# Attention scores handed over in halves, a convolution tap by tap, and a last expert in two parts: one change in four places of a hybrid kernel

## Chip, cores and metric

The kernel runs on the 8 cores of one Trainium2 chip. The cores do not exchange data: two cores share a batch element of 1024 tokens, and each delivers 512 of them. The metric is the time of the slowest core in device microseconds.

## What is computed

The reference is a stack of four residual blocks. Cut to what matters:

```
x = x + attn(layernorm(x))        # 16 heads of 8, relu(q k^T) divided by its row sum, then a projection and a layernorm
x = x + ffn(layernorm(x))         # 8 experts, the top 2 by router logits, and 2 shared ones
x = x + ssm(layernorm(x))         # convolution of 4 taps, silu, softplus delta, scan over 16 states, gate
x = x + ffn(layernorm(x))

scan:  h = exp(delta * A) * h + delta * x * B ;  y = sum over n of h * C
ffn:   out = sum over experts of share_e * (silu(x @ proj_e) * (x @ gate_e)) @ down_e
```

All inputs are float32, and the matmuls of the ffn blocks are made of a high and a low part each, so that a product takes three matmuls.

## The kernel before

The work is staged in blocks that follow one another: attention (with the stages of the first ffn chunk woven in), the first ffn over two chunks of 512 tokens, the state space block, and the second ffn over the core's own chunk. Each engine has its own program, written out in order, and waits on counting semaphores. Nothing is scheduled by a planner: tables of numbers (`FIRST_CHUNK`, `AT_DECAY`, `AT_UNIT`, `NEXT`) say at which step a stage is put into an engine's program.

**Attention** (`attention`, L138) has 64 steps m: two halves of queries, four groups of four heads, eight tiles of 128 keys. In a step PE makes the scores of step m + 1 (four matmuls for four heads, in two pairs of two banks each, `score`), then perhaps a task from `misc_tasks`, then the values of step m (four matmuls into four strips of one bank, `values`). The pairs live in a ring of three; `relu(u)` scales and clips a pair of 1024 columns into `w`, and `ON_ACT` says whether ACT or DVE does it. Pair 2m is on ACT and pair 2m + 1 on DVE, except in twelve steps (`ACT_HAS_BOTH`) where DVE has a stage of the first ffn chunk to do, or one step in twelve of the first half. PE waits once for each pair before its bank is written again, and for both pairs before the values. At the end of each eight steps ACT copies the sum out (`o_out`, L292). In step 32 ACT also takes the exponential of A_log (L315), which waits for the last weights that SP loads.

**ffn** (`Experts.run`): for expert s, `gate` (ACT, silu), `hide` (DVE, times the share and times the gate), `high_out` (ACT, cast), the subtraction that gives the low part (POOL, L809), and `down` on PE with three matmuls. Behind the last expert ACT copies the sum, PE turns it, DVE adds it to x, and in the last block SP stores it. Beside the second chunk of the first ffn run the first stages of the state space block (`StateSpace.at`).

**State space** (`StateSpace.run`): 32 units, first 16 for the tokens before the core's own (half 0), then 16 for its own. For the first 16 ACT makes a decay (`decay`, two to a unit, into three PSUM banks), and DVE shrinks the feed to one carried state a channel (L1451). In between, the own tokens are normalised, turned, convolved (`convolve`, 4 taps for each of two channel tiles), passed through silu (`channels_out`, which needs a table load before and after), lowered and raised to delta (`lower`, `raise_z`, `magnitude`, `soften`, `make_delta`). `AT_DECAY` places ACT's stages before the decay of that number, `AT_UNIT` those of DVE and POOL before a unit, and `CONVOLVE_AT` makes PE wait for so many shrunk units. Then come 16 scans on DVE (L1465). Their feeds are made on DVE, on POOL, or on ACT with a turn on PE (`turn_feed`, L1547). POOL multiplies each state by C, and PE sums the parts (L1598). The skip's matmuls (L1586) stand before the sum `SKIP_AT`. Feeds on DVE need a row spread over the partitions by PE (L1504, `SPREAD_AT`).

## Time and profile before

| | us |
|---|---|
| median of 3 runs | 365.95 |
| lowest and highest | 353.06 and 375.09 |
| the profiled execution | 350.26 |
| its span, core 0 | 348.5 |
| busy PE / DVE / ACT / POOL on core 0 | 302.2 / 232.0 / 209.4 / 149.3 |

The profile is of one execution, on its slowest core. "Busy" is the time that an engine spends in instructions; an idle time counts only where the engine is the one that others wait for. In the timeline, a row gives start, duration, engine, line, instruction and shape; in brackets at its end stand the idle time before it and what ended that. Attention lasts until 139, the first ffn until 216, the state space block until 308, and the second ffn until the end.

### The profile page before, as it was taken

How to read it: one execution, taken by the hardware profiler on the slowest of the kernel's cores; microseconds unless marked ns; L12 is line 12 of the kernel's file. 1: busy time of each engine (PE TensorE's matmuls, PEld its weight loads, DVE VectorE, ACT ScalarE, POOL GpSimd, SP SyncE). 2: the span in 40 equal slices, each digit the busy share in tenths (PEclk: the TensorE clock that was granted, in tenths of full speed). 3: DMA queues.
4: the chain of work that ended last, by engine and by line, in shares of the span. 5: the costliest groups of instructions: out<-in, count | busy, mean ns of one | idle time of the engine just before them, and what ended most of it. 6: DMA issues, size and time to landing. Idle time of an engine off the chain costs nothing. (4 is left out here: it accounts for less than half of the span.)

```text
span 348.5 us, 4839 instructions; the slowest of 8 cores (343.3 to 348.5 us)
## 1 busy us (share of the span) xinstructions
PE 302.2 (87%) x1557; PEld 149.9 (43%) x1557; DVE 232.0 (67%) x432; ACT 209.4 (60%) x316; POOL 149.3 (43%) x122
## 2 busy tenths in 40 slices
PE   7999999979889987989988995976648999988993
PEld 3522223222332422756665552323225555455771
DVE  5378586756667555387963238875997997856552
ACT  1367667654678785343444364689859999401651
POOL 4000008972031000194448031896669897410652
PEclk9999999998999999899999996799677999999997
DMA  5043428340000000000000022032302332000001
GB/s 136 0 105 100 100 48 263 84 118 0 2 0 2 0 3 1 2 1 0 0 3 0 0 47 81 36 113 78 145 8 71 103 107 74 2 0 1 0 2 30
DMA packets 15754, 16.27 MB, mean 47 GB/s; under 512 B 4209, under 2 KB 9906, under 8 KB 15730
## 3 DMA queue, kind: packets, MB, share of 16 engines
q1 hardware_dynamic: 15010, 15.31, 15.9%
q10 hardware_dynamic: 720, 0.66, 0.8%
q8 instruction: 13, 0.21, 0.2%
q14 instruction: 11, 0.09, 0.1%
HBM read 11.90 MB, written 0.39 MB: 35 GB/s over the span
## 5 line engine op out<-in xcount | busy, mean ns | idle before, releaser
L285 ACT ACTIVATE att_w<-att_scores 128x1024 f32<-128x1024 f32 x76 | 75.5, 1025 | 30.6 <-PE att_scores L451 30.6
L367 DVE TENSOR_SCALAR att_w<-att_scores 128x1024 f32<-128x1024 f32 x52 | 63.7, 1225 | 35.7 <-PE att_scores L451 35.5
L809 POOL TENSOR_TENSOR ffn_hidden_low<-ffn_hidden,ffn_hidden_high 128x512 fp32r<-128x512 f32 x30 | 38.5, 1290 | 88.8 <-ACT ffn_hidden_high L830 88.7
L465 PE MATMUL att_psO<-att_w,att_v_in 128*32 128x512 f32 x512 | 69.3, 614 | 4.9 <-ACT att_oT L292 2.3
L451 PEld LDWEIGHTS att_scores<-att_q,att_k 32*128 32x128 f32 x256 | 17.5, 183 | 57.8 <-issue 53.8
L451 PE MATMUL att_scores<-att_q,att_k 32*128 32x512 f32 x256 | 38.8, 499 | 3.2 <-ACT att_w L285 2.8
L1332 POOL TENSOR_TENSOR ssm_part<-ssm_state,ssm_c_all 128x1024 f32<-128x1024 f32 x15 | 35.4, 2368 | 6.9 <-DVE ssm_state L1465 6.9
L865 DVE TENSOR_TENSOR ffn_silu<-ffn_silu,ffn_psC 128x512 f32<-128x512 f32 x24 | 16.4, 684 | 25.4 <-PE ffn_psC L918 23.4
L823 ACT ACTIVATE ffn_silu<-ffn_psP 128x512 f32<-128x512 f32 x30 | 18.0, 600 | 24.9 <-PE ffn_psP L690 24.9
L1184 POOL TENSOR_TENSOR ssm_feed<-ssm_dx,ssm_b_all 128x1024 f32<-128x1024 f32 x12 | 28.1, 2365 | 7.0 <-DVE ssm_feed L1451 4.3
L1598 PE MATMUL ssm_psX<-ssm_part,ident 128*128 128x512 f32 x60 | 31.0, 614 | 0.0
L830 ACT CAST ffn_hidden_high<-ffn_hidden 128x512 fp32r<-128x512 f32 x30 | 18.6, 619 | 10.8 <-DVE ffn_hidden L870 9.8
L870 DVE TENSOR_TENSOR ffn_hidden<-ffn_silu,ffn_psG 128x512 f32<-128x512 f32 x30 | 20.5, 686 | 6.0 <-PE ffn_psG L690 4.9
L1394 ACT ACTIVATE ssm_psD<-ssm_suffix,neg_a 128x512 f32<-128x512 f32 x32 | 20.4, 678 | 5.7 <-PEq L742 3.0
L1451 DVE SCALAR_TENSOR_TENSOR ssm_feed<-ssm_psD,ssm_feed 128x512 f32<-128x512 f32 x32 | 20.4, 686 | 4.9 <-ACT ssm_psD L1394 4.5
L1547 PEld LDWEIGHTS ssm_psX<-ident,ssm_scaled 128*128 128x128 f32 x104 | 13.5, 147 | 20.5 <-issue 11.2
L1403 ACT ACTIVATE ssm_scaled<-ssm_dx_turned,ssm_b_columns 128x256 f32<-128x256 f32 x52 | 22.0, 494 | 0.0
L1547 PE MATMUL ssm_psX<-ident,ssm_scaled 128*128 128x128 f32 x104 | 16.4, 285 | 6.0 <-ACT ssm_scaled L1403 6.0
L249 POOL TENSOR_TENSOR xn<-xn,b_out 128x1024 f32<-128x1024 f32 x1 | 2.4, 2377 | 43.5 <-DMA part_rows<-in_part_rows 43.5
L465 PEld LDWEIGHTS att_psO<-att_w,att_v_in 128*32 128x32 f32 x512 | 10.7, 109 | 22.2 <-issue 17.4
L690 PE MATMUL ffn_psP<-ffn_xnT_high,w_high 128*128 128x512 f32 x30 | 15.7, 524 | 4.5 <-DVE ffn_hidden L870 3.2
L1465 DVE TENSOR_TENSOR_SCAN ssm_state<-ssm_suffix,ssm_carry,ssm_psX 128x512 f32<-128x512 f32 x14 | 17.8, 1277 | 2.1 <-PE ssm_psX L1547 1.7
(243 smaller groups left out, 529.2 us busy)
## 6 DMA issues: line engine op xcount, KB each, us to landing
ssm_c_all<-bc_rows SPq DMA_DIRECT2D x16, 256.0 KB, 3.7
ssm_b_all<-bc_rows SPq DMA_DIRECT2D x12, 256.0 KB, 3.9
att_k<-att_two_terms SPq DMA_DIRECT2D x28, 64.0 KB, 2.1
att_q<-att_two_terms SPq DMA_DIRECT2D x28, 64.0 KB, 2.1
w<-in_fc SPq DMA_DIRECT2D x1, 1024.0 KB, 9.5
x<-in_x SPq DMA_DIRECT2D x2, 256.0 KB, 4.1
w<-in_fc SPq DMA_DIRECT2D x1, 512.0 KB, 5.8
conv_w<-in_conv_w SPq DMA_DIRECT2D x1, 512.0 KB
```

Source lines behind the costliest of these rows:

```text
L285: act.activation(w[:, u % W_RING], scores[u % RING][:, :].rearrange("p (h q) -> p h q", h=2), ACT.Relu, scale=SCALE).then_inc(act_relu, 1)
L367: dve.tensor_scalar(w[:, u % W_RING], scores[u % RING][:, :].rearrange("p (h q) -> p h q", h=2), SCALE, 0.0, ALU.mult, ALU.max).then_inc(d ...
L451: mm = pe.matmul(scores[u % RING][:, j * HALF:(j + 1) * HALF], qk["k"][r, g, kt * P:(kt + 1) * P], qk["q"][r, g, halves[half]], start=True ...
L465: mm = pe.matmul(psO[j * STRIP:(j + 1) * STRIP, :], v_in[:, kt, (g * HG + j) * VW:(g * HG + j) * VW + STRIP], w[:, (2 * m + j // 2) % W_RI ...
L809: pool.tensor_tensor(hidden_low[:, n % RING_H], hidden[:, n % RING_H], hidden_high[:, n % RING_H].bitcast(F32), ALU.subtract).then_inc(low ...
L870: dve.tensor_tensor(hidden[:, n % RING_H], silu[:, s % 2], psG[s % 2][:, :], ALU.mult).then_inc(hidden_ready, 1)
L1184: pool.tensor_tensor(self.feed[:, i % SSM_RING], self.dx[:, :, cols], b, ALU.mult).then_inc(self.pool_feed, 1)
L1332: pool.tensor_tensor(part_place(n), state[:, OWN_AT[n] % SSM_RING], c, ALU.mult).then_inc(pool_out, 1)
L1394: act.activation(out, span, ACT.Exp, scale=k.neg_a[:, e, n:n + 1]).then_inc(decay_ready, 1)
L1403: ins = act.mul(scaled[:, place % 2, t], dx_turned[:, t], b_columns[:, t, n:n + 1])
L1547: mm = pe.transpose(psF[e][:, t * P:(t + 1) * P], scaled[:, place % 2, t, e * P:(e + 1) * P], k.ident[:, :])
L1598: mm = pe.matmul(psY[e][:, :], k.ident[:, :], part_place(n)[:, e], start=False, stop=(n == MN - 1))
```

## The change

1. Attention: scores go to ACT and DVE in halves q = 2u + j of 512 columns, each with its own signal and wait. `HALVES_ON_ACT` gives the number of a step's four halves that ACT takes: two, but three in 20 steps, four in 3, one in 3. The values of a head wait for their own half. Stages of the first chunk move by up to two steps. The exponential of A_log comes in step 36.
2. State space: the own convolution runs tap by tap over both channel tiles, with waits of its own. The skip's matmuls stand before the second sum, not the eleventh. Unit 2 and not 3 is fed by DVE, and unit 18 by ACT. Four warm matmuls are gone. Stages of ACT, DVE and POOL are placed anew.
3. The last expert of each ffn block is worked in two parts of 256 columns. In the last block its low part is made on DVE.

```diff
+HALF_SETS = {2: (True, False, True, False), 3: (True, False, True, True), 4: (True, True, True, True), 1: (False, False, True, False)}
+HALVES_ON_ACT = {2: 1, 4: 3, 9: 1, 13: 3, 14: 3, 16: 3, 22: 3, 27: 3, 31: 3, 32: 3, 36: 1, 38: 3, 40: 3, 41: 3, 42: 3,
+                 44: 4, 47: 4, 48: 3, 49: 3, 53: 4, 54: 3, 56: 3, 57: 3, 58: 3, 59: 3, 63: 3}
+            def relu(q):
+                u, j = divmod(q, 2)
+                act.wait_ge(scored, q + 1)
                 if u >= W_RING:
                     act.wait_ge(valued, (u - W_RING) // 2 + 1)
+                act.activation(w[:, u % W_RING, j], scores[u % RING][:, halves[j]], ACT.Relu, scale=SCALE).then_inc(act_relu, 1)
...
-                if m == STEPS // 2:
+                if m == STEPS // 2 + 4:
...
                     for j in range(2):
+                        if u >= RING:
+                            wait_relu(pe, 2 * (u - RING) + j)
                         r = slice((2 * pair + j) * STRIP, (2 * pair + j + 1) * STRIP)
+                        pe.matmul(scores[u % RING][:, halves[j]], qk["k"][r, g, kt * P:(kt + 1) * P],
+                                  qk["q"][r, g, halves[half]], start=True, stop=True).then_inc(scored, 1)
...
-                wait_relu(pe, 2 * m)
-                wait_relu(pe, 2 * m + 1)
                 for j in range(HG):
+                    wait_relu(pe, 4 * m + j)
...
+            def parts_of(c, s):
+
+                if (c, s) == (chunks - 1, NE - 1):
+                    return [(slice(part * HALF // 2, (part + 1) * HALF // 2), part) for part in range(2)]
+                return [(slice(0, HALF), 0)]
...
+                        if LAST_LOW_ON_DVE and c == chunks - 1:
+                            low_out(dve, c, s)
...
-WARM_OWN = 4
+WARM_OWN = 0
...
-FEED_ON_DVE = {0, 1, 3, 7, 11} | {OWN + n for n in (0, 2)}
-FEED_ON_ACT = {OWN + n for n in range(3, MN)}
+FEED_ON_DVE = {0, 1, 2, 7, 11, OWN}
+FEED_ON_ACT = {OWN + n for n in range(2, MN)}
...
-SKIP_AT = 10
+SKIP_AT = 1
...
+AT_DECAY = dict(normalise=2, xT_out=3, channels_out=16, low_out=17, magnitude=20, soften=21, columns=26, dx_out=33)
...
-CONVOLVE_AT = 1, 6
-AT_UNIT = dict(make_delta=14, feed_own=15, store=10, residual=18)
+CONVOLVE_AT = 1, 3, 5, 7
+AT_UNIT = dict(make_delta=11, feed_own=14, store=10, residual=21)
...
+    def convolve_tap(self, pe, h, t, psC):
...
+        for e in range(MT):
+            mm = pe.matmul(psC[e][:, :], self.k.conv_w[:, t, e * P:(e + 1) * P], self.xT[:, h, first:first + HALF], start=(t == 0), stop=(t == MC - 1))
```

How the instructions move is best seen in the engines' orders. PE in attention before, from the end of the first projection on: the values of step 0 (`att_psO`), then the scores of step 2.

```order
L465 MATMUL att_psO<-att_w,att_v_in 32x512 [waits att_dve_relu,att_act_relu,att_v_ready]
L465 MATMUL att_psO<-att_w,att_v_in 32x512 x3
L451 MATMUL att_scores<-att_q,att_k 128x512 [waits att_dve_relu,att_first_split]
L451 MATMUL att_scores<-att_q,att_k 128x512
L451 MATMUL att_scores<-att_q,att_k 128x512 [waits att_act_relu]
L451 MATMUL att_scores<-att_q,att_k 128x512
```

The same place of PE in the changed kernel:

```order
L467 MATMUL att_psO<-att_w,att_v_in 32x512 [waits att_act_relu,att_v_ready]
L467 MATMUL att_psO<-att_w,att_v_in 32x512 [waits att_dve_relu]
L467 MATMUL att_psO<-att_w,att_v_in 32x512 [waits att_act_relu]
L467 MATMUL att_psO<-att_w,att_v_in 32x512 [waits att_dve_relu]
L455 MATMUL att_scores<-att_q,att_k 128x512 [waits att_act_relu,att_first_split]
L455 MATMUL att_scores<-att_q,att_k 128x512 [waits att_dve_relu]
L455 MATMUL att_scores<-att_q,att_k 128x512 [waits att_act_relu]
L455 MATMUL att_scores<-att_q,att_k 128x512 [waits att_dve_relu]
```

Each matmul has its own wait now, and the order of the matmuls is the same.

PE in the state space block before, from the own turn (L1097) to the first sums (L1598). `conv_w` marks the convolution, `low` the spreads and the raise, `w_d_diag` the W_D products, `ssm_scaled` the feeds of ACT.

```order
L1097 MATMUL ssm_psX<-ident,ssm_xr 128x128 x4
L1504 MATMUL ssm_psX<-low,ident 128x512
L1111 MATMUL ssm_psX<-ssm_xT,conv_w 128x512 x8
L1122 MATMUL ssm_psX<-ssm_xs,w_low 96x512 x2
L1143 MATMUL ssm_psX<-low,wd 128x512 x2
L1504 MATMUL ssm_psX<-low,ident 128x512
L1526 MATMUL ssm_psX<-w_low,ssm_xs 128x16 x8
L1573 MATMUL ssm_psX<-ssm_xs,w_d_diag 128x512 x2
L1504 MATMUL ssm_psX<-low,ident 128x512
L1537 MATMUL ssm_psX<-ident,ssm_dx 128x128 x8
L1504 MATMUL ssm_psX<-low,ident 128x512
L1547 MATMUL ssm_psX<-ident,ssm_scaled 128x128 x8
```

The same stretch in the changed kernel, up to the skip's matmuls (`skip_w`):

```order
L1131 MATMUL ssm_psX<-ident,ssm_xr 128x128 x4
L1549 MATMUL ssm_psX<-low,ident 128x512
L1155 MATMUL ssm_psX<-ssm_xT,conv_w 128x512 x8
L1549 MATMUL ssm_psX<-low,ident 128x512
L1167 MATMUL ssm_psX<-ssm_xs,w_low 96x512 x2
...
L1592 MATMUL ssm_psX<-ident,ssm_scaled 128x128 x12
L1643 MATMUL ssm_psX<-ssm_part,ident 128x512
L1592 MATMUL ssm_psX<-ident,ssm_scaled 128x128 x4
L1643 MATMUL ssm_psX<-ssm_part,ident 128x512
L1631 MATMUL ssm_psD<-ssm_xT,skip_w 128x512 x2
L1592 MATMUL ssm_psX<-ident,ssm_scaled 128x128 x4
```

The spread for unit 11 stands before the lowering, the spread for unit 18 is gone, and the skip stands behind the first unit's sums.

ACT around the exponential of A_log (L315, then L318), before and in the changed kernel:

```order
L285 ACTIVATE att_w<-att_scores 128x1024 x8
L292 COPY att_oT<-att_psO 128x512
L315 ACTIVATE neg_a<-a_log 128x32
L285 ACTIVATE att_w<-att_scores 128x1024 x5
```

```order
L289 ACTIVATE att_w<-att_scores 128x512 x19
L295 COPY att_oT<-att_psO 128x512
L289 ACTIVATE att_w<-att_scores 128x512 x7
L318 ACTIVATE neg_a<-a_log 128x32
L289 ACTIVATE att_w<-att_scores 128x512 x2
```

It stood behind the copy of the fourth block's sum, and stands seven halves later.

## Rows read from the trace of the kernel before

**Rows 1.** Spans and granted clock of two cores

```profile
core 0: 348.5 us, clock 0.946
core 1: 343.6 us, clock 0.955
```

**Rows 2.** Timeline of PE, ordinary attention steps: scores, start and duration in us

```profile
62.34 0.50 PE L451 MATMUL att_scores<-att_q,att_k 32*128 32x512 f32 x4
...
63.77 0.69 PE L451 MATMUL att_scores<-att_q,att_k 32*128 32x512 f32 x4
...
65.39 0.51 PE L451 MATMUL att_scores<-att_q,att_k 32*128 32x512 f32 x4
```

**Rows 3.** Timeline of PE around a step with both relus on ACT

```profile
99.45 0.69 PE L451 MATMUL att_scores<-att_q,att_k 32*128 32x512 f32 x4
100.64 1.06 PE L465 MATMUL att_psO<-att_w,att_v_in 128*32 128x512 f32 x8 [0.50 <-ACT att_w L285]
101.64 0.50 PE L451 MATMUL att_scores<-att_q,att_k 32*128 32x512 f32 x4
```

**Rows 4.** Timeline of PE: scores of steps 2, 34 and 62

```profile
21.46 0.51 PE L451 MATMUL att_scores<-att_q,att_k 32*128 32x512 f32 x4
...
75.31 0.50 PE L451 MATMUL att_scores<-att_q,att_k 32*128 32x512 f32 x2
...
131.56 0.51 PE L451 MATMUL att_scores<-att_q,att_k 32*128 32x512 f32 x4
```

**Rows 5.** Timeline of ACT, PE and DVE, steps 32 to 36

```profile
76.39 0.23 ACT L315 ACTIVATE neg_a<-a_log 128x32 f32<-128x32 f32 x1 [2.18 <-DMA keep<-in_keep]
...
77.58 0.49 PE L451 MATMUL att_scores<-att_q,att_k 32*128 32x512 f32 x2 [1.78 <-ACT att_w L285]
...
82.58 0.51 PE L451 MATMUL att_scores<-att_q,att_k 32*128 32x512 f32 x4
...
83.12 1.02 ACT L285 ACTIVATE att_w<-att_scores 128x1024 f32<-128x1024 f32 x1 [0.80 <-PE att_scores L451]
83.16 1.23 DVE L367 TENSOR_SCALAR att_w<-att_scores 128x1024 f32<-128x1024 f32 x1 [0.59 <-PE att_scores L451]
```

**Rows 6.** Stretch: us, busy PE, PEld, DVE, ACT, POOL, then the granted clock

```profile
78.60:82.00 3.40, 3.40 (x17) 0.68 (x20) 2.03 (x5) 0.71 (x1) 1.84 (x4) 0.50 0.00 0
```

**Rows 7.** Timeline of DVE, state space block: the two longest waits

```profile
236.87 0.69 DVE L1451 SCALAR_TENSOR_TENSOR ssm_feed<-ssm_psD,ssm_feed 128x512 f32<-128x512 f32 x1 [3.55 <-ACT ssm_psD L1394]
...
240.44 1.22 DVE L1314 TENSOR_TENSOR ssm_feed<-ssm_dx,ssm_psX 128x1024 f32<-128x1024 f32 x1 [1.10 <-PE ssm_psX L1504]
```

**Rows 8.** Timeline of all engines, the scans: skip, wait behind it, last feed and unit

```profile
290.40 1.88 PE L1586 MATMUL ssm_psD<-ssm_xT,skip_w 128*128 128x512 f32 x4
...
292.85 2.58 DVE L1465 TENSOR_TENSOR_SCAN ssm_state<-ssm_suffix,ssm_carry,ssm_psX 128x512 f32<-128x512 f32 x2 [1.74 <-PE ssm_psX L1547]
...
294.47 1.69 ACT L1403 ACTIVATE ssm_scaled<-ssm_dx_turned,ssm_b_columns 128x256 f32<-128x256 f32 x4
...
298.04 1.28 DVE L1465 TENSOR_TENSOR_SCAN ssm_state<-ssm_suffix,ssm_carry,ssm_psX 128x512 f32<-128x512 f32 x1
```

**Rows 9.** Timeline, second ffn: 256 columns on DVE, and the last expert

```profile
316.10 0.42 DVE L639 TENSOR_TENSOR ffn_above<-ffn_logit 128x256 f32<-128x256 f32 x1
...
339.69 0.69 DVE L865 TENSOR_TENSOR ffn_silu<-ffn_silu,ffn_psC 128x512 f32<-128x512 f32 x1 [0.92 <-PE ffn_psC L918]
...
341.83 1.27 POOL L809 TENSOR_TENSOR ffn_hidden_low<-ffn_hidden,ffn_hidden_high 128x512 fp32r<-128x512 f32 x1 [1.03 <-ACT ffn_hidden_high L830]
...
343.69 0.59 ACT L842 COPY ffn_oT<-ffn_psO 128x512 f32<-128x512 f32 x1 [1.94 <-PE ffn_psO L928]
...
345.03 0.69 DVE L879 TENSOR_TENSOR x<-x,ffn_psY 128x512 f32<-128x512 f32 x1 [3.92 <-PE ffn_psY L936]
```

**Rows 10.** Groups by line and shape: count, busy us, mean ns of one, idle before

```profile
L285 ACT ACTIVATE att_w<-att_scores 128x1024 f32<-128x1024 f32 x76 | 75.5, 1025 | 30.6 <-PE att_scores L451 30.6
L367 DVE TENSOR_SCALAR att_w<-att_scores 128x1024 f32<-128x1024 f32 x52 | 63.7, 1225 | 35.7 <-PE att_scores L451 35.5
```

More of the change, by code:

```diff
@@ L307, in _ @@
             for m in range(STEPS + 1):
-                for u in (2 * m, 2 * m + 1):
-                    if u < PAIRS and ON_ACT[u]:
-                        relu(u)
+                for q in range(4 * m, 4 * m + 4):
+                    if q < 2 * PAIRS and ON_ACT[q]:
+                        relu(q)
                 if m and m % TB == 0:
                     o_out(m // TB - 1)
-                if m == STEPS // 2:
+                if m == STEPS // 2 + 4:
                     act.wait_ge(k.ssm_weights_loaded, k.ssm_weights_total)
@@ L385, in _ @@
             for m in range(STEPS + 1):
-                for u in (2 * m, 2 * m + 1):
-                    if u < PAIRS and not ON_ACT[u]:
-                        relu(u)
+                for q in range(4 * m, 4 * m + 4):
+                    if q < 2 * PAIRS and not ON_ACT[q]:
+                        relu(q)
                 kind, *what = tasks.get(m - 1, ("",))
@@ L787, in _ @@
                 def _(sp):
[L788 to L792 removed]
+                    stores = [(c, cols, more) for c in range(chunks) for cols, more in parts_of(c, NE - 1)]
+                    for c, cols, more in stores:
+                        sp.wait_ge(o_added, c + 1 + more)
+                        dst = out[c * HALF + cols.start:c * HALF + cols.stop].rearrange("(t p) d -> p t d", p=P)
+                        sp.dma_start(dst, self.chunk(k.x, c)[:, cols.start // P:cols.stop // P]).then_inc(k.stored, 16)
+                    sp.wait_ge(k.stored, len(stores) * 16)
             if beside is not None:
@@ L797, in _, with low_signal, low_out @@
                     beside.at(sp, "sp", 0)
+            LAST_LOW_ON_DVE = out is not None
+            def low_signal(c, s, more):
+                if LAST_LOW_ON_DVE and (c, s) == (chunks - 1, NE - 1):
+                    return hidden_ready, chunks * NE + len(parts_of(c, s)) + more
+                return low_ready, c * NE + s + 1 + more
+            def low_out(eng, c, s):
+                n = c * NE + s
+                for cols, more in parts_of(c, s):
+                    eng.wait_ge(high_ready, n + 1 + more)
+                    eng.tensor_tensor(hidden_low[:, n % RING_H, cols], hidden[:, n % RING_H, cols], hidden_high[:, n % RING_H, cols].bitcast(F32),
+                                      ALU.subtract).then_inc(low_signal(c, s, more)[0], 1)
             @block.gpsimd
@@ L806, in body @@
                 def body(c, s):
[L807 to L810 removed]
+                    if not LAST_LOW_ON_DVE or (c, s) != (chunks - 1, NE - 1):
+                        low_out(pool, c, s)
                     if beside and c == chunks - 1:
@@ L934, in turn_out @@
                         pe.wait_ge(o_added, c)
-                    for j in range(CT):
-                        mm = pe.transpose(out_place(c)[:, j * P:(j + 1) * P], oT[:, j * P:(j + 1) * P], k.ident[:, :])
-                    mm.then_inc(o_turned, 1)
+                    for cols, more in parts_of(c, NE - 1):
+                        pe.wait_ge(o_copied, c + 1 + more)
+                        for j in range(cols.start // P, cols.stop // P):
+                            mm = pe.transpose(out_place(c, more)[:, j * P:(j + 1) * P], oT[:, j * P:(j + 1) * P], k.ident[:, :])
+                        mm.then_inc(o_turned, 1)
                 def warm(products):
@@ L1011 @@
 OWN_SPREADS = [n for n in range(MN) if FEED_BY[OWN + n] == "dve"]
-AT_DECAY = dict(normalise=3, xT_out=5, channels_out=15, low_out=16, magnitude=19, soften=21, columns=22, dx_out=34)
-SPREAD_AT = ("first", "first", "turn", "convolve") + ("last",) * (len(EARLY_SPREADS) - 4)
-CONVOLVE_AT = 1, 6
-AT_UNIT = dict(make_delta=14, feed_own=15, store=10, residual=18)
+AT_DECAY = dict(normalise=2, xT_out=3, channels_out=16, low_out=17, magnitude=20, soften=21, columns=26, dx_out=33)
+SPREAD_AT = ("first", "first", "turn", "convolve", "lower")
+CONVOLVE_AT = 1, 3, 5, 7
+AT_UNIT = dict(make_delta=11, feed_own=14, store=10, residual=21)
 class StateSpace:
@@ L1557, in _ @@
                 early_spreads("convolve")
-                for e in range(MT):
-                    pe.wait_ge(walked, CONVOLVE_AT[e] * MT)
-                    self.convolve(pe, own, e, psC[e])
+                for t in range(MC):
+                    pe.wait_ge(walked, CONVOLVE_AT[t] * MT)
+                    self.convolve_tap(pe, own, t, psC)
                 early_spreads("lower")
```

109 lines of the change are left out of this document (52 added, 57 removed).

## The prediction

> **What bounds the kernel now.** I read the cores first, then the stages, then the timeline of each stage that the change touches. The span is that of core 0, 348.5 us; core 1 needs 343.6 [rows 1]. The profiled execution took 350.26 us, so 1.76 us lie around the span. It stands 15.7 below the median of the three runs (365.95) and 2.8 below their lowest (353.06); the sum is made against 350.26. A measurement of this kernel can tell about 2% from no change, here 7.0 us, so "faster" means below 343.3.
>
> Attention, 20 to 139 us, is bound by PE. A step is the next step's scores and this step's values. The quickest distance from scores to scores is 1.43 us (62.34 to 63.77), and the one behind it is 1.62 [rows 2]. The 0.18 is the second pair of scores, which needs the relu of ACT from the step before. In a step that has both relus on ACT the values wait 0.50 and the distance is 2.19 [rows 3]. From the scores at 21.46 to those at 75.31 are 32 steps, from those at 82.58 to those at 131.56 are 26 [rows 4, 5]. At 1.43 they would take 45.8 and 37.2. PE's other work in them is 3.9 (two projections of some 1.06, three turns of 0.59) and 5.3 (three turns, the first chunk's turns, projection and routing). Of 53.85 and 48.98 us, 4.1 and 6.5 are left: that is all that any handover can win there. Around 76 us there is one more wait: ACT's exponential of A_log waits 2.18 for the last small weight transfer, PE's scores wait 1.78 for the relu behind it, and PE's clock is at its half level, 1.2 GHz, from 78.6 to 82.0 [rows 6].
>
> In the state space block the shrinks on DVE set the pace until 255; DVE's longest wait there is 3.55 us, for a decay that ACT gives only after the own channels and a table load [rows 7]. The scans behind it are paced by PE, with two feeds and two sums a unit; DVE waits 1.74 for PE where the skip's 1.88 of matmuls stand between the feeds [rows 8]. At the end, everything waits in one chain for POOL's subtraction of 1.27 and what follows [rows 9].
>
> **The change, part by part.**
>
> *Halves.* A relu of 1024 columns takes 1025 ns on ACT and 1225 on DVE [rows 10]. A copy of 512 takes 0.59 on ACT [rows 9], so one half is taken as 0.59 alone and 0.53 behind another (the two relus of 1024 on end take 0.95 each); a half on DVE as 0.69 and 0.61. In a step of two and two, with ACT starting 0.54 after the scores [rows 5], the third half is through at 0.54 + 1.12 = 1.66, the fourth, on DVE, at 0.54 + 1.30 = 1.84. The values want them from 1.43 + 0.44 = 1.87. The next scores' second pair needs only the first two halves, ready at 1.23 and not 1.56. So such a step should come down to 1.43. A step with three halves on ACT ends at 0.54 + 1.65 = 2.19, some 0.27 late; one with four at 2.75, 0.8 late (against 0.76 in a step with both relus on ACT before). The table has 20 steps of three and 3 of four; half of them stand beside PE work of 0.59 or more, which hides them. First stretch: three block ends, where values wait for the copy of psO, 1.2; eight steps of three, 1.3 left uncovered; 2.5 against 4.1, a gain of 1.6. Second: block ends 2.0, steps of three 1.6, of four 1.6; 5.2 against 6.5, a gain of 1.3. The last steps give 0.5. Together 3.4. Bounds: nothing of it, or 10.6 if all is hidden; and below nothing, if a half costs what a short instruction costs and not what the difference of two long ones says.
>
> *The exponential four steps later.* Step 36 comes after 77.9 us on any count, and the transfer landed at 76.4 [rows 5], so the wait goes: 1.8, and the four PE items at half clock, 1.6 more: 3.4. Cover that could fail: the transfer's time is set by SP's own issues, which are not moved. Bounds 1.8 and 3.4. Core 1 never had the half clock and gains less here, so core 0 stays the slowest, but closer.
>
> *Own convolution tap by tap.* The same eight records of matmul, now cut at shrinks 2, 6, 10, 14. Two taps' worth no longer wait in one piece behind shrink 12. The last tap (1.8) ends about 1.8 after shrink 14; then two channels, a table load of 1.28 and a decay of 0.69 as before. DVE stops one shrink later (0.61) and some 1.4 shorter than 3.55, less the third of a microsecond that the last tap starts later. I take 1.4. The spread for unit 11 is made before its wait of 1.10 [rows 7], but the two calls on the soft tile (1.05 each) now stand before a decay that DVE wants, so these two cancel: 0. The column copy stands four decays later, and behind it on PE are the W_D products and the spread for unit 16, at half clock: a new wait of about 0.6. Four warm products (1.9) go; PE was ahead of what it waited for there, 0 either way. Decay stretch: 0.8, bounds -1.5 and 3.
>
> *Skip at the second sum, one feed more on ACT.* The 1.74 at 292.85 goes, and so does DVE's product for unit 18 (1.2). But the skip now stands before the feed of unit 20, costing up to 1.9 (3.8 at half clock), and then ACT is next: its last scaled feed ended at 294.47 + 1.69 = 296.16, the scan of unit 31 began at 298.04. With ACT 0.8 earlier and 0.6 for PE's turn, that scan starts at 296.0, 2.0 earlier. This 2.0 holds the 0.8 of the decay stretch. I take 2.0 for the whole block, bounds -1.5 and 4.5. The residual on POOL comes three units later; the sums that it delays stand behind feeds that are themselves late, so I cost it at nothing; without that cover it is POOL's 3 us once, which the lower bound holds in part.
>
> *Last expert in two parts.* First block: DVE is late there anyway, with its scans over delta, and its second add costs 0.2 more: -0.2. Last block: a DVE operation of 256 columns takes 0.42 [rows 9]. From 339.69 four of them end at 341.45; the low halves on DVE at 341.87 and 342.32 and not at 343.10 on POOL; PE's last product ends near 342.75; two copies of 0.37, a turn, an add of 0.42: 344.5, against 345.72. Gain 1.3 with the shorter store; bounds 0.5 and 2.
>
> Sum: 3.4 + 3.4 + 2.0 - 0.2 + 1.3 = 9.9. 350.26 - 9.9 = 340.4 us.
>
> *A rule against it.* The scores now signal four times a step, not twice. In the trace the two signals that PE gives at 82.58 let ACT start at 83.12 and DVE at 83.16 [rows 5], 0.04 apart. The Trainium skill (TensorE: Matmul & The Clock Gate, "The cost: per-tile semaphore tail") says that the increments of concurrent tiles serialize, at 26.3 ns each; by it a step's last half is 0.05 later, an estimate of 3.4 us over 64 steps, 343.8 in all, if every increment lay on the path. The 0.04 of the row agrees with it.
>
> **Rivals.**
> 1. *The halves only pay for themselves.* If two more signals at 0.04 lie on the path of each of 64 steps (5.1 us), attention gives -1.7 and not 3.4, and the time is 345.5. For it: a step of two and two has only 0.03 to spare. Against it: the PE queue has other work before the last half is wanted.
> 2. *All handover waits go:* attention gives 10, the time is 333.8. For it: all relus together are 75.5 us on ACT and 63.7 on DVE [rows 10], in 118 us of attention. Against it: 23 steps with more than two halves on ACT.
> 3. *Slower.* ACT becomes the bound of attention. Place: the 20 steps of three and 3 of four. If a half costs ACT 0.70 on end (a decay of 512 columns with its table lookup takes that much), a step of three takes 2.1 and not 1.43, one of four 2.8: 13.4 + 4.1 = 17.5, and the ordinary steps 0. Nothing is left of the 3.4, so the change costs 17.5 - 10.6 + 5.1 - 6.5 = 5.5 net, and the time is 355.8. It decides from about 0.6 for a half on end. Against it: 0.95 for a whole relu on end.
> 4. *The spaced taps lose PE's clock.* Between taps PE stands still for 0.7, and the warm products are gone. At half level the eight records take 7.3 more, of which 4 are not hidden: 344.5 to 346.
>
> **How the numbers follow.** Forecast 0.55, its own range 336 to 345; rival 1 0.17; rival 2 0.17; rival 3 0.05; rival 4 0.06. Faster: 0.86 of the forecast (0.47), rival 2 (0.17) and a fifth of rivals 1 and 4 (0.02): 0.66. Slower: rival 3, 0.05. The same: 0.29. The range goes from rival 2 to 352: rivals 1 and 4, the 2.8 by which even the lowest of the runs lies above the profiled execution, and part of the way to rival 3. The three runs spread over 22 us, which no term here explains.
>
> **What would show it.** Right: distances of 1.43 to 1.46 in steps of two and two; no transfer behind ACT's exponential and PE's clock full from 78 to 82; core 0 within 3 us of core 1; DVE's longest wait among the shrinks near 2; the last scan started by ACT's feeds and not by the skip; the add of the last half some 1.2 us earlier against the start of the last expert's first product on DVE. Wrong: distances of 1.5 or more in ordinary steps with PE waiting for DVE; two or more waits of over 1 us around the skip's new place; a half clock among the taps. If attention as a whole shrinks by less than 3 us or by more than 12, my sum fails there.

## The result, and the profile after

The changed kernel needs 0.957 of the time of before (95% interval 0.9535 to 0.9605), 4.3% less. The median of its four runs is 344.73 us (337.64 to 351.48), that of the kernel before beside them 359.79. Its profiled execution took 338.3, against 350.26: 12.0 less where I had forecast 9.9. In some executions of most kernels here, and in all those of three of them (attention alone, the changed kernel once more, the convolution by channel), two or more cores have a mean clock under 0.92 and are 8 us or more longer, so a "mean span" below is the mean over all the other cores of all executions of a kernel, and the ratio to before of the convolution by channel, 0.9987 (0.9949 to 1.0025), is not used.

The cores first, as [rows 1] of before; after the span stands the mean granted clock of TensorE:

```profile
core 0: 335.5 us, clock 0.946
core 1: 335.0 us, clock 0.964
...
core 4: 334.0 us, clock 0.959
...
core 7: 336.5 us, clock 0.947
```

Core 0 is no longer 5 us behind core 1. The stages are read from the timelines of all the cores: until the first block's first gate product on PE, until the statistic on DVE that opens the state space block (216.4 on core 0 of before), until its first scan, until the second block's first statistic, and to the end. Means over the cores, in us:

| kernel | attention | first ffn | to first scan | scans | second ffn | span |
|---|---|---|---|---|---|---|
| before | 138.0 | 75.3 | 38.9 | 53.2 | 40.2 | 345.65 |
| changed | 131.2 | 75.2 | 37.5 | 53.1 | 38.35 | 335.3 |

On core 0, for which the forecast was made, the stages are 9.2, 1.5, 0.7, -0.1 and 1.8 shorter, 13.0 in all. The slowest core of the changed kernel is core 7, 1.0 longer than core 0, and so 12.0 are left. The 1.5 of the first ffn is a stretch of half clock at its start (140.1 to 143.5 on core 0 of before). Two cores of before have it and one of the changed kernel.

Attention, PE of the changed kernel on core 0, from the scores before the values of step 41 on (as [rows 2, 3]):

```profile
87.58 0.51 PE L455 MATMUL att_scores<-att_q,att_k 32*128 32x512 f32 x4
88.03 1.07 PE L467 MATMUL att_psO<-att_w,att_v_in 128*32 128x512 f32 x8
89.02 0.51 PE L455 MATMUL att_scores<-att_q,att_k 32*128 32x512 f32 x4
...
90.72 0.67 PE L455 MATMUL att_scores<-att_q,att_k 32*128 32x512 f32 x4
...
92.47 0.50 PE L455 MATMUL att_scores<-att_q,att_k 32*128 32x512 f32 x4
92.91 1.51 PE L467 MATMUL att_psO<-att_w,att_v_in 128*32 128x512 f32 x8
94.35 0.51 PE L455 MATMUL att_scores<-att_q,att_k 32*128 32x512 f32 x4
...
95.79 0.51 PE L455 MATMUL att_scores<-att_q,att_k 32*128 32x512 f32 x4
```

The distances are 1.44 with three halves on ACT (step 41), 1.70 with three again (42), 1.75 with two while DVE has statistics to make (43), 1.88 with four (44), and 1.44 with two (45). The 1.62 of [rows 2] is gone, and no step of 2.19 as in [rows 3] is left. But the 1.75 and the 1.88 together are 0.77 over two plain steps, as much as the 2.19 was over one. What wait there is lies inside the row of the values, which grows from 1.07 to 1.51. The relus by shape (as [rows 10]), and ACT with six halves on end:

```profile
L289 ACT ACTIVATE att_w<-att_scores 128x512 f32<-128x512 f32 x151 | 79.8, 606 | 22.0 <-PE att_scores L455 21.6
L371 DVE TENSOR_SCALAR att_w<-att_scores 128x512 f32<-128x512 f32 x105 | 68.3, 687 | 21.7 <-PE att_scores L455 19.4
```

```profile
91.26 3.04 ACT L289 ACTIVATE att_w<-att_scores 128x512 f32<-128x512 f32 x6 [0.59 <-PE att_scores L455]
...
94.88 1.09 ACT L289 ACTIVATE att_w<-att_scores 128x512 f32<-128x512 f32 x2 [0.57 <-PE att_scores L455]
```

A half alone is 0.60; two on end are 1.09, so the second costs 0.49, and six are 3.04, again 0.49 for each further one. I had reckoned with 0.53. The Trainium skill (ScalarE: Activation LUTs, "What ACT_TABLE_LOAD costs") has 186 ns and 0.833 for a column, less 93 where two overlap: 612 and 519, estimates beside the 606 and 490 of these rows.

The exponential, and the clock in the stretch of [rows 6], both core 0 (columns as there):

```profile
78.10 0.22 ACT L318 ACTIVATE neg_a<-a_log 128x32 f32<-128x32 f32 x1
```

```profile
78.60:82.00 3.40, 3.40 (x36) 0.81 (x28) 2.81 (x5) 2.44 (x6) 3.09 (x6) 1.00 0.02 5
```

No transfer stands behind it, and the clock is full where it was 0.50. In the state space block DVE's longest wait among the shrinks, [rows 7], has gone from 3.55 to 2.46:

```profile
225.56 0.69 DVE L1496 SCALAR_TENSOR_TENSOR ssm_feed<-ssm_psD,ssm_feed 128x512 f32<-128x512 f32 x1 [2.46 <-ACT ssm_psD L1439]
...
232.03 0.69 DVE L1496 SCALAR_TENSOR_TENSOR ssm_feed<-ssm_psD,ssm_feed 128x512 f32<-128x512 f32 x1 [1.79 <-ACT ssm_psD L1439]
...
241.21 1.22 DVE L1359 TENSOR_TENSOR ssm_feed<-ssm_dx,ssm_psX 128x1024 f32<-128x1024 f32 x1 [1.19 <-PE ssm_psX L1549]
```

Two other waits stand beside it. The 1.79 is behind ACT's two calls on the soft tile, where before had 0.53, and the 1.19 is for the spread of unit 16, where before had none; the 1.10 for unit 11 is gone. All waits of DVE over 0.15 in this stretch sum to 6.8, and to 7.1 in before.

The skip, [rows 8], in its new place, all engines of core 0:

```profile
255.18 1.88 PE L1631 MATMUL ssm_psD<-ssm_xT,skip_w 128*128 128x512 f32 x4
...
257.64 2.58 DVE L1510 TENSOR_TENSOR_SCAN ssm_state<-ssm_suffix,ssm_carry,ssm_psX 128x512 f32<-128x512 f32 x2 [2.26 <-PE ssm_psX L1592]
...
258.84 1.71 ACT L1448 ACTIVATE ssm_scaled<-ssm_dx_turned,ssm_b_columns 128x256 f32<-128x256 f32 x4 [1.71 <-PE ssm_psX L1592]
...
286.79 1.28 DVE L1510 TENSOR_TENSOR_SCAN ssm_state<-ssm_dx,ssm_carry,ssm_psX 128x512 f32<-128x512 f32 x1 [0.25 <-PE ssm_psX L1592]
```

The 1.88 of the skip now makes both DVE (2.26) and ACT (1.71) wait. From the first scan to this last unit it is 43.05 us, and it was 42.92 in before. But core 0 has half clock from 244.6 to 254.9, in the first scans. Four of the eight cores have 6.8 us of it there and not 10.2; there ACT waits 0.95 to 1.2 and the same distance is 42.3 to 42.5. Core 1:

```profile
257.17 2.58 DVE L1510 TENSOR_TENSOR_SCAN ssm_state<-ssm_suffix,ssm_carry,ssm_psX 128x512 f32<-128x512 f32 x2 [1.76 <-PE ssm_psX L1592]
...
258.37 1.71 ACT L1448 ACTIVATE ssm_scaled<-ssm_dx_turned,ssm_b_columns 128x256 f32<-128x256 f32 x4 [1.11 <-PE ssm_psX L1592]
```

The end of the last block, [rows 9]:

```profile
328.25 0.42 DVE L894 TENSOR_TENSOR ffn_silu<-ffn_silu,ffn_psC 128x256 f32<-128x256 f32 x1 [0.92 <-PE ffn_psC L950]
...
329.83 0.98 DVE L823 TENSOR_TENSOR ffn_hidden_low<-ffn_hidden,ffn_hidden_high 128x256 fp32r<-128x256 f32 x2
...
332.24 0.42 DVE L912 TENSOR_TENSOR x<-x,ffn_psY 128x256 f32<-128x256 f32 x1 [1.44 <-PE ffn_psY L970]
332.58 0.41 DVE L912 TENSOR_TENSOR x<-x,ffn_psX 128x256 f32<-128x256 f32 x1
```

From the start of DVE's first product to the end of the last add it is 4.74 us, against 6.03 in [rows 9].

### The profile page after: what moved, and what is told of

It is laid out like the page before. It is cut to its first block and busy times, and to the rows that moved or that the text cites. A ratio compares the mean times of both kernels' runs of the same rounds, so it can differ in the third digit from the quotient of the medians.

```text
span 336.5 us, 5070 instructions; the slowest of 8 cores (334.0 to 336.5 us)
## 1 busy us (share of the span) xinstructions
PE 298.0 (89%) x1565; PEld 147.1 (44%) x1565; DVE 236.1 (70%) x492; ACT 215.5 (64%) x401; POOL 148.0 (44%) x122
## 5 line engine op out<-in xcount | busy, mean ns | idle before, releaser
L289 ACT ACTIVATE att_w<-att_scores 128x512 f32<-128x512 f32 x151 | 80.0, 609 | 21.9 <-PE att_scores L455 21.6
L371 DVE TENSOR_SCALAR att_w<-att_scores 128x512 f32<-128x512 f32 x105 | 68.3, 687 | 21.7 <-PE att_scores L455 19.4
L823 POOL TENSOR_TENSOR ffn_hidden_low<-ffn_hidden,ffn_hidden_high 128x512 fp32r<-128x512 f32 (+1 forms) x30 | 37.3, 1251 | 83.9 <-ACT ffn_hidden_high L857 83.9
L455 PEld LDWEIGHTS att_scores<-att_q,att_k 32*128 32x128 f32 x256 | 13.0, 181 | 53.7 <-issue 52.7
L894 DVE TENSOR_TENSOR ffn_silu<-ffn_silu,ffn_psC 128x512 f32<-128x512 f32 (+1 forms) x26 | 16.7, 644 | 25.3 <-PE ffn_psC L950 23.3
L455 PE MATMUL att_scores<-att_q,att_k 32*128 32x512 f32 x256 | 33.7, 495 | 0.8 <-ACT att_v_in L282 0.4
L849 ACT ACTIVATE ffn_silu<-ffn_psP 128x512 f32<-128x512 f32 (+1 forms) x32 | 18.2, 574 | 23.5 <-PE ffn_psP L692 23.4
L857 ACT CAST ffn_hidden_high<-ffn_hidden 128x512 fp32r<-128x512 f32 (+1 forms) x32 | 18.9, 593 | 11.3 <-DVE ffn_hidden L899 10.3
L899 DVE TENSOR_TENSOR ffn_hidden<-ffn_silu,ffn_psG 128x512 f32<-128x512 f32 (+1 forms) x32 | 20.8, 653 | 4.2 <-PE ffn_psG L692 3.4
L467 PEld LDWEIGHTS att_psO<-att_w,att_v_in 128*32 128x32 f32 x512 | 11.9, 108 | 21.1 <-issue 11.8
L1510 DVE TENSOR_TENSOR_SCAN ssm_state<-ssm_dx,ssm_carry,ssm_psX 128x512 f32<-128x512 f32 x14 | 17.9, 1279 | 2.3 <-PE ssm_psX L1592 1.8
```

Source lines behind the costliest of these rows:

```text
L289: act.activation(w[:, u % W_RING, j], scores[u % RING][:, halves[j]], ACT.Relu, scale=SCALE).then_inc(act_relu, 1)
L371: dve.tensor_scalar(w[:, u % W_RING, j], scores[u % RING][:, halves[j]], SCALE, 0.0, ALU.mult, ALU.max).then_inc(dve_relu, 1)
L455: pe.matmul(scores[u % RING][:, halves[j]], qk["k"][r, g, kt * P:(kt + 1) * P], qk["q"][r, g, halves[half]], start=True, stop=True).then_i ...
L467: mm = pe.matmul(psO[j * STRIP:(j + 1) * STRIP, :], v_in[:, kt, (g * HG + j) * VW:(g * HG + j) * VW + STRIP], w[:, (2 * m + j // 2) % W_RI ...
L823: eng.tensor_tensor(hidden_low[:, n % RING_H, cols], hidden[:, n % RING_H, cols], hidden_high[:, n % RING_H, cols].bitcast(F32), ALU.subtr ...
L899: dve.tensor_tensor(hidden[:, n % RING_H, cols], silu[:, s % 2, cols], psG[s % 2][:, cols], ALU.mult).then_inc(hidden_ready, 1)
```

## The experiments

### One part of the change at a time

Attention alone (all edits in attention, on the kernel before):

> Before with the attention edits alone (scores handed over in halves, the new tables of relus and of the first block's work, the exponential at step 36). If the stages' times of the changed kernel can be added up, attention shrinks on core 0 by 9.2 us (from 139.9 to about 130.7 at the first block's first gate product) and on core 1 by about 5, and half a clock of the first block on core 0 goes too (1.5): slowest core 7.5 to 10.5 us under before, ratio 0.970 to 0.979. Rival, that the gain is my forecast's 6.8 for all of it and the rest of the changed kernel's gain came from later stages: ratio 0.980 to 0.985.

The exponential alone:

```diff
-                if m == STEPS // 2:
+                if m == STEPS // 2 + 4:
```

> Before with one edit: ACT's exponential of the state space's weights stands behind step 36 in place of step 32. Theory: it waits for a transfer that lands at 78.6 in all cases, so on core 0 PE's wait of 1.78 and the half clock from 78.6 to 82.0 go: 3.4 us on the cores that have the stall (0 and 4), and at most 0.5 on the odd cores, so that the slowest core gains 2 to 3.5, ratio 0.990 to 0.995. With the stall gone, the half clock at the start of the first block on core 0 (140.1 to 143.5) may go too: up to 1.5 more. Rival: the wait only moves to the relus of steps 36 and 37 and nothing is gained, ratio 0.998 to 1.002.

The state space alone (convolution by taps, tables, no warm products, skip at the second sum):

> Before with the state space edits alone (own convolution tap by tap, spread and feed tables, no warm products, skip at the second sum). By the changed kernel's stages on core 0: from the state space's first statistic to the first scan 0.7 shorter, from there to the second block's first statistic 0.1 longer: 0.6 in all, ratio 0.996 to 1.000. By my forecast 2.0 us: ratio 0.993 to 0.996.

The last expert of both ffn blocks alone:

> Before with the last expert of each block in two parts alone. By the changed kernel's last block: 1.5 to 1.8 us sooner at its end, the first block's last expert between 0 and 0.3 slower; slowest core 1.2 to 1.8 us under before, ratio 0.995 to 0.997. Rival, that the last stretch is set by the store's time from issue to landing, which two transfers don't shorten: ratio 0.998 to 1.002.

Measured, against the mean span of the kernel before in executions beside them, 346.9 (give or take 0.4):

| kernel | mean span | against before | the profile's stage |
|---|---|---|---|
| attention | 338.6 | -8.3 | attention 138.0 to 130.8 |
| exponential | 344.4 | -2.5 | attention 138.0 to 135.7 |
| state space | 345.05 | -1.85 | to first scan -1.2, scans -0.2 |
| last expert | 345.5 | -1.4 | second ffn 40.2 to 38.3 |

Each difference is good to 0.5 to 0.7 us. The three blocks sum to -11.55; the changed kernel's mean span, 335.2, is 11.8 under before's in its own later comparison (347.0). So the parts add up. For attention, the changed kernel's stages were confirmed. For the exponential the expectation was wrong in two points. It had the stall on two cores; the wait is on every core of before, 0.26 to 2.91 long. And it had, as that for attention had, the half clock at the first ffn's start go. It does not: it is on two of the four cores over 0.92 with attention alone and on four of six with the exponential alone, so no edit is shown to remove it. ACT's row in before on cores 1 and 2, and in the state space run on core 0:

```profile
74.63 0.23 ACT L315 ACTIVATE neg_a<-a_log 128x32 f32<-128x32 f32 x1 [1.08 <-DMA keep<-in_keep]
...
77.16 0.23 ACT L315 ACTIVATE neg_a<-a_log 128x32 f32<-128x32 f32 x1 [2.91 <-DMA keep<-in_keep]
```

```profile
78.14 0.23 ACT L315 ACTIVATE neg_a<-a_log 128x32 f32<-128x32 f32 x1 [4.83 <-DMA keep<-in_keep]
```

Which cores are late changes from execution to execution: the ninetieth of a hundred spans is 6.9 us over the tenth in before, and 2.9 with the exponential moved. The time is that of the slowest core, so this costs more than the mean of 2.5 says. The ratios of the state space and the last expert alone, 0.9989 (0.9947 to 1.003) and 0.9987 (0.9948 to 1.0025), tell nothing, as the stall hides them; the mean spans do. The rival of the last-expert run, that the store's landing sets the end, is out: the stage is 1.9 shorter.

### Tables, skip and warm products, on the changed kernel

> The changed kernel once more, beside the runs below that alter it. Mean span over the undisturbed cores of all its runs again 335.2, give or take 0.4; PE's half clock from the start of the state space 13.6 us long on some cores and 10.2 on the others, the first ones about 1.4 us later from the state space's first statistic to the second block's.

Mean span 335.3 (give or take 0.2).

```diff
-HALVES_ON_ACT = {2: 1, 4: 3, 9: 1, 13: 3, 14: 3, 16: 3, 22: 3, 27: 3, 31: 3, 32: 3, 36: 1, 38: 3, 40: 3, 41: 3, 42: 3,
...
+HALVES_ON_ACT = {m: 4 for m in {FIRST_CHUNK[stage] + 1 for stage in ON_DVE} | set(range(ACT_EXTRA - 1, STEPS // 2, ACT_EXTRA))}
```

(with the old `FIRST_CHUNK` too)

> The changed kernel with the old tables of attention: both engines' shares whole (four halves on ACT in the twelve old steps, two elsewhere) and the first block's work at its old steps. Theory: the gain of the halves is the handover and the tables are worth the part of it beyond my forecast (5.8 over all the cores against 3.4 forecast), so attention is 1.5 to 3 us longer than in the changed kernel. Rival one, that the tables are worth nothing: mean span within 0.5. Rival two, that a fixed balance in halves makes the handover useless: 5 us or more longer.

Mean span 337.55, 2.3 longer (give or take 0.7), all of it in attention (133.5 against 131.2). Theory confirmed. PE of this kernel, core 2, where four halves are on ACT:

```profile
89.35 0.74 PE L454 MATMUL att_scores<-att_q,att_k 32*128 32x512 f32 x4
90.02 1.60 PE L466 MATMUL att_psO<-att_w,att_v_in 128*32 128x512 f32 x8
91.54 0.51 PE L454 MATMUL att_scores<-att_q,att_k 32*128 32x512 f32 x4
```

The distance is 2.19, just as with two whole relus on ACT [rows 3]: the handover in halves takes nothing off such a step. The tables replace one step with 0.76 too much mostly by steps with 0.27 or nothing. The scores of steps 2, 34, 36 and 62, as [rows 4, 5], show where the rest is; this kernel on core 2, then the changed one on core 0:

```profile
20.50 0.51 PE L454 MATMUL att_scores<-att_q,att_k 32*128 32x512 f32 x4
...
72.86 0.51 PE L454 MATMUL att_scores<-att_q,att_k 32*128 32x512 f32 x4
...
76.31 0.51 PE L454 MATMUL att_scores<-att_q,att_k 32*128 32x512 f32 x4
...
125.32 0.51 PE L454 MATMUL att_scores<-att_q,att_k 32*128 32x512 f32 x4
```

```profile
20.43 0.50 PE L455 MATMUL att_scores<-att_q,att_k 32*128 32x512 f32 x4
...
73.56 0.50 PE L455 MATMUL att_scores<-att_q,att_k 32*128 32x512 f32 x4
...
77.01 0.51 PE L455 MATMUL att_scores<-att_q,att_k 32*128 32x512 f32 x4
...
122.72 0.50 PE L455 MATMUL att_scores<-att_q,att_k 32*128 32x512 f32 x4
```

The first stretch is 53.85 in before, 52.36 here and 53.13 in the changed kernel; the second is 48.98, 49.01 and 45.71. Within each kernel the cores agree to 0.1. So the handover alone gives 1.5 in the first stretch and nothing in the second; the tables give 3.3 in the second and cost 0.8 in the first. With what lies ahead of step 2 (0.4) and behind step 62 (0.35) attention gains 4.75 without the exponential (4.9 by the stages, 135.7 to 130.8), of which 2.2 are the handover and 2.55 the tables. No run has the old balance up to step 33 and the new one behind it; by these rows it should be 0.8 quicker still, an estimate.

```diff
-SKIP_AT = 1
+SKIP_AT = 10
```

> The changed kernel with the skip's products at the tenth sum again (SKIP_AT 10). Theory: at the second sum they stand ahead of the spread that ACT's feed waits for, ACT waits 1.7 there and ends the stretch, so the last scan starts 0.8 to 2.0 us sooner than in the changed kernel and the mean span is 0.5 to 1.5 under it. Rival, that ACT's work in the scans is bound by something later and the wait costs nothing: within 0.3. Rival of the other sign: the wait of 1.74 [rows 8] is back at the twelfth sum and costs 0.5 to 1.

Mean span 334.6, 0.65 shorter (give or take 0.3); ratio to before 0.9552 (0.9504 to 0.9601). The wait of 1.74 is back, and yet on core 0 the last unit starts 42.26 us after the first scan and not 43.05:

```profile
280.73 2.58 DVE L1510 TENSOR_TENSOR_SCAN ssm_state<-ssm_dx,ssm_carry,ssm_psX 128x512 f32<-128x512 f32 x2 [1.74 <-PE ssm_psX L1592]
```

That pair is not like beside like, as core 0 has 6.8 us of half clock in its first scans in this run and 10.2 in the changed kernel. Over all cores with 6.8 the distance is 42.3 against 42.45 in the changed kernel, and over those with 10.2 it is 42.6 against 43.2. The mean spans say the same: 334.4 against 334.8 for cores with a mean clock of 0.95 or more, 335.0 against 335.7 for those under it. So the skip at the second sum costs 0.15 with the short stretch and 0.6 with the long one, where ACT's wait behind it is 1.7 to 1.95 and not 0.95 to 1.2. That it is ACT's wait that costs, and not DVE's, is argued from these rows and not shown by a run of its own. This part of the change is a small loss: the theory's direction is confirmed, its 0.8 to 2.0 for the last scan is not reached.

```diff
-WARM_OWN = 0
+WARM_OWN = 4
```

> The changed kernel with the four products on no data ahead of the own turn again (WARM_OWN 4). Theory: without them PE's half clock at the state space's start lasts 13.6 us in place of 10.2 on some cores, and the first scan is 0.5 to 1.0 later there; with them all cores show 10.2 and the mean span is 0.3 to 1.0 lower. Rival, that the tap order alone sets the clock's return: the same mixture of 13.6 and 10.2, and the products themselves cost up to 0.4.

Mean span 336.5, 1.2 longer (give or take 0.4). Half of the theory held: all eight cores show 10.2 us of half clock from the state space's start, where the changed kernel has 13.6 on five. But the time goes the other way. Core 1 of the changed kernel and of this one (us, busy time of the engines, then the clock):

```profile
202.70:212.70 10.00, 6.96 (x13) 2.88 (x13) 8.59 (x23) 4.14 (x9) 4.07 (x3) 0.50 0.07 24
233.40:240.00 6.60, 3.32 (x4) 1.51 (x5) 6.60 (x19) 5.36 (x10) 4.72 (x3) 0.50 0.77 177
```

```profile
200.20:210.30 10.10, 6.88 (x16) 3.41 (x16) 8.69 (x21) 2.93 (x7) 3.82 (x5) 0.50 0.00 1
230.90:241.00 10.10, 5.43 (x7) 2.24 (x8) 7.99 (x22) 8.05 (x14) 7.95 (x4) 0.50 0.41 126
```

With the products the second half-clock stretch, behind PE's wait for the columns, is 10.2 long on seven cores, in the changed kernel on four, and 6.8 on the others (in before, which also has the products, it is 6.8 on all eight); the feeds and turns before the first scan run in it, and that stage is 38.2 and not 37.5. Why the second stretch follows the first in this way isn't settled by these runs.

### The price of a signal

On the kernel before, relus whole:

```diff
-                act.wait_ge(scored, u + 1)
+                act.wait_ge(scored, 2 * u + 2)
...
-                                       qk["q"][r, g, halves[half]], start=True, stop=True)
-                    mm.then_inc(scored, 1)
+                                       qk["q"][r, g, halves[half]], start=True, stop=True).then_inc(scored, 1)
```

> The kernel before with a signal on each of the four score products of a step (two more a step, 128 in all) and nothing else: the relus stay whole and wait for twice the count. By the Trainium skill's rate of 26.3 ns for an increment (its page TensorE: Matmul & The Clock Gate, section The cost: per-tile semaphore tail) 3.4 us more. By the rival that I priced at 0.04 a signal 5.1 us more. Theory after the result: the plain steps of the changed kernel are no longer apart than those of before (1.43 to 1.46), so the signals lie under the relus and the mean span stays within 0.5 of before's 346.9.

Mean span 347.7 against 347.4 of before beside it: 0.3 longer, give or take 0.8; ratio 1.0044 (0.9993 to 1.0096). The distances from scores to scores tell it closer. Core 3, steps 36 and 62:

```profile
79.77 0.71 PE L451 MATMUL att_scores<-att_q,att_k 32*128 32x512 f32 x4
...
129.03 0.51 PE L451 MATMUL att_scores<-att_q,att_k 32*128 32x512 f32 x4
```

That is 49.26, and 49.3 on the others, where before has 48.98; the first stretch is 54.15 and not 53.85, again on all cores. So 58 steps are 0.6 longer, some 5 ns for each signal more. Both 3.4 and 5.1 are outside. If an increment takes the 26.3 ns of the Trainium skill's rule (TensorE: Matmul & The Clock Gate, "The cost: per-tile semaphore tail"), most of it lies where nobody waits for it in this loop; step by step that is not shown.

### The exponential, the taps and a better version

On the changed kernel:

```diff
-                if m == STEPS // 2 + 4:
+                if m == STEPS // 2:
```

> The changed kernel with ACT's exponential at step 32 again. Theory: the transfer that it waits for lands at 73.8 to 78.4 on all the cores whatever attention does, step 32 now comes some 1.5 to 2 us sooner, so every core waits, 1 to 5 us, and more cores show PE's half clock behind it: mean span 3 to 5 us over the changed kernel's 335.2, its spread from core to core as wide as before's again (6 us from the tenth to the ninetieth of a hundred). Rival: it is worth the same 2.4 as in before, since the halves hide a part of the wait.

Mean span 338.3, 3.1 longer (give or take 0.8); ratio 0.9725 (0.9674 to 0.9776). The theory is confirmed in size and spread, but not in that more cores would show half clock behind the wait: three do, for 6.8 us, where four cores of before had 3.4. Against the 0.957 of the changed kernel this is 1.55% of some 351 us, 5.4 us in the time of the slowest core (give or take 2), nearly twice the mean. Core 2, the latest (the second fence has the columns of [rows 6]):

```profile
77.50 0.79 PE L455 MATMUL att_scores<-att_q,att_k 32*128 32x512 f32 x2 [3.76 <-ACT att_w L289]
```

```profile
76.60:83.20 6.60, 5.70 (x26) 1.69 (x26) 2.62 (x6) 3.28 (x7) 4.01 (x7) 0.50 0.01 2
```

PE waits 3.76 and then works at half clock until 83.3.

```diff
-CONVOLVE_AT = 1, 3, 5, 7
+CONVOLVE_AT = 1, 6
...
-                for t in range(MC):
+                for e in range(MT):
...
-                    pe.wait_ge(walked, CONVOLVE_AT[t] * MT)
-                    self.convolve_tap(pe, own, t, psC)
+                    pe.wait_ge(walked, CONVOLVE_AT[e] * MT)
+                    self.convolve(pe, own, e, psC[e])
```

> The changed kernel with the own convolution by channel tile again, two groups of four products at the first and the sixth unit, everything else of the change kept. Theory: the order by taps is worth the 1.4 of my forecast in the stretch ahead of the first scan, and with PE idle some 2 us between the two groups the half clock from the state space's start is 13.6 long on more cores: mean span 0.8 to 2.0 over 335.2. Rival: DVE and ACT set the stretch and the taps are worth nothing, within 0.3.

Mean span 336.3, 1.05 longer (give or take 0.35) than the changed kernel, which ran in another series, where before was 347.0 and not 347.4. By the stage to the first scan it is 1.65 (39.2 on this run's four cores over 0.92, against 37.5). Theory confirmed. Core 0, PE and then DVE:

```profile
213.51 3.60 PE L1145 MATMUL ssm_psX<-ssm_xT,conv_w 128*128 128x512 f32 x8
219.26 5.40 PE L1145 MATMUL ssm_psX<-ssm_xT,conv_w 128*128 128x512 f32 x8 [2.14 <-DVE ssm_feed L1496]
```

```profile
227.49 0.69 DVE L1496 SCALAR_TENSOR_TENSOR ssm_feed<-ssm_psD,ssm_feed 128x512 f32<-128x512 f32 x1 [4.59 <-ACT ssm_psD L1439]
```

PE idles 2.14 between the tiles, its clock is at 0.50 from 220.3 to 223.7, the second tile takes 5.40, and DVE waits 4.59 where it waits 2.46 with taps. Five of the eight cores have such a half-clock stretch in this run, and none in the changed kernel, so it is not the spaced taps that lose the clock. Most of what the taps are worth is this clock: up to the first scan cores 0 and 4 need 39.1 and 39.3, where the changed kernel has 36.8 to 37.3 on cores with the same half clock behind it; core 5, which keeps its clock through the gap, needs 38.5 against 38.0. But the undivided gap does not lose the clock by itself. Core 7 keeps it through a gap of 2.69, and so does before through one of 2.25, with full clock from 222.0 to 242.5 and a second tile of 3.70:

```profile
230.41 3.70 PE L1111 MATMUL ssm_psX<-ssm_xT,conv_w 128*128 128x512 f32 x8 [2.25 <-DVE ssm_feed L1451]
```

What else it takes is not settled by these runs.

```diff
-SKIP_AT = 1
+SKIP_AT = 10
...
-AT_DECAY = dict(normalise=2, xT_out=3, channels_out=16, low_out=17, magnitude=20, soften=21, columns=26, dx_out=33)
+AT_DECAY = dict(normalise=2, xT_out=3, channels_out=16, low_out=17, magnitude=20, soften=21, columns=22, dx_out=33)
```

> The changed kernel with the skip at the tenth sum and the columns after 22 units in place of 26. Theory: PE's idle time of 5.85 ahead of the products with W_D shrinks by some 3, so the second half clock is at most 6.8 long on all the cores, and the soft calls that now stand behind the columns cost nothing: mean span 0.3 to 1.0 under the 334.6 of the run with the late skip alone, which would be the shortest of all. Rival, by my forecast's term for the columns: 0.6 over it.

Mean span 334.3, 0.95 under the changed kernel's and 0.3 under that with the late skip alone (give or take 0.25, and from another series); ratio to before 0.9538 (0.9498 to 0.9579), median 336.68. It is the shortest of all by its mean span; by the ratios alone it can't be told from the changed kernel. PE on core 0:

```profile
232.22 3.75 PE L1618 MATMUL ssm_psX<-ssm_xs,w_d_diag 128*128 128x512 f32 x4 [2.53 <-ACT ssm_b_columns L1470]
```

The idle time of 5.85 is down to 2.53 and the first scan comes 0.5 sooner than with the late skip alone. But the expectation missed the rest: the scans are 0.3 longer, and half clock stands in them from 241.1 to 254.7 on this core.

## Why the prediction came out as it did

**Direction and size.** 9.9 of 350.26 were forecast, 12.0 came in the profiled execution. The likeliest case was the right one, but its terms were off in both directions, and what brings them to a good sum is partly luck. The 1.5 of the first ffn on core 0 is all luck: no term had it, and no edit is shown to cause it.

**Halves, 3.4.** It was 4.75. The mechanism held in the ordinary steps (1.43 to 1.46), and a step of three is 0.27 late, as worked out, where nothing hides it (1.70). The mis-sized step is the one on steps of three and four halves on ACT. I had left 5.2 us uncovered in the second stretch; core 0 shows 3.2 (45.7 from scores to scores, less 37.2 and 5.3). I had priced a half on end at 0.53 and it is 0.49, and a step of four at 0.8, while outside the block ends no step is longer than its work on PE by more than 0.45. The first stretch went the other way: 0.7 gained and not 1.6. The handover by itself gives 1.5 there, and the new tables take 0.8 back, in part as steps of three stand at two of the block ends, which wait 0.8 and not 0.4 (that stretch has four block ends, and I had counted three). The sum did not part the handover from the tables, which are half of the gain.

**The exponential, 3.4.** On core 0 the two steps at it are 3.8 shorter: right in mechanism and nearly in size. Wrong was that core 1 does not gain and that the landing at 76.4 is a fixed time. In the kernels that have the exponential in step 32 it starts, right behind its transfer, at 73.7 to 79.4 by core and execution. So the edit is worth 2.5 to 3.1 in the mean and 5.4 in the slowest core, more than any other single edit tried. Step 36 comes at 77.9 to 79.4, so the latest landings are not covered: in three of the runs with the exponential there (attention alone, the old balance, the convolution by channel) one core still waits about 0.5 for the transfer.

**State space, 2.0.** 1.85 in the mean span, but 0.6 on core 0. Up to the first scan core 0 is 0.7 shorter, where 0.8 was forecast. DVE's wait is 2.46 and not near 2, so 1.1 less and not 1.4; the two soft calls add 1.26 where the spread for unit 11 saves 1.10, which nearly cancels as I had it; and the wait behind the late columns is 1.19 on core 0, 0.26 on core 1, where I took 0.6. The order by taps is worth 1.05 to 1.65. The warm products, costed at 0, are worth 1.2 when left out of this kernel. The skip is where a step failed: I had the last unit 1.2 earlier within the scans, with the skip's 1.88 in front of a feed bounded but not charged. On core 0 it comes 0.13 later. The skip's place itself costs 0.15 to 0.6, where I credited a gain; ACT waits for it too.

**Last expert, -0.2 and 1.3.** The first block changes by less than 0.1. The last gives 1.85 in the mean, and 1.76 on core 0: 1.29 between first product and last add, where 1.2 was worked out; 0.27 behind it, where the two stores end sooner; and 0.2 ahead of it.

**Rivals.** One (signals on the path, 345.5) is out by the run with more signals. Two (all waits go) is out by the 3.4 and 3.2 us left in the two stretches. Three (ACT the bound) needed 0.60 for a half on end, and it is 0.49. Four (the spaced taps lose the clock) is out: on core 0 the clock is full from 213.9, and the taps run from 213.72 to 222.7. What is true of it is that without the warm products the half clock ahead of them is 13.6 long on five cores. The Trainium skill's rule on increments (TensorE: Matmul & The Clock Gate, "The cost: per-tile semaphore tail"), taken as a cost on the path, is not borne out: 0.6 us in 58 steps, where it gives 3.1, an estimate.

## What to carry over

Where every core waits for a transfer of uncertain landing, move the wait behind the latest landing seen: the slowest of eight cores pays the tail, not the mean, and on some cores PE's clock falls behind the wait. When whole handovers are cut in two, give the freed grain to the balance as well: an engine that keeps both shares of a step gains nothing from halves (2.19 either way). Try each stretch of such a table by itself: here one stretch won 3.3 and the other lost 0.8. A block of matmuls that can stand in several places belongs where only one engine waits for it; here that is worth 0.15 to 0.6. And before two cores are compared, look at the half-clock stretches of both.

## What the runs showed of the hardware

- The same program has a half-clock stretch of 13.6 us on five cores and of 10.2 on three, at the start of the state space block, in one and the same execution; four products ahead of it made it 10.2 on all, and then the next was 10.2 on seven cores and not on four.
- The instruction that waits for one small transfer, issued at the same place of the program, starts at 73.7 to 79.4 us, up to 5.7 apart from core to core and from one execution to the next.
- The same wait of PE between two tiles was followed by 3.4 us of half clock on five of eight cores (2.14 on core 0) and by full clock on the other three (2.69 on core 7), in one and the same execution.
- A relu of 512 columns is 0.60 on ACT alone and 0.49 behind another; on DVE 0.69 and 0.60. So cutting 1024 columns in two costs either engine some 0.07 (1.09 against 1.025 on ACT, 1.29 against 1.225 on DVE).
- 116 more signals from PE in 58 steps cost 0.6 us.
